# A vision tower on one core: first loads issued from two queues, a base product in three passes, and a low-rank product as a 64-row tile next to a 32-row product

## The chip, the cores and the metric

The kernel runs on one core of one Trainium2 chip. Five instruction streams matter here, each executed in its own order: PE (TensorE, the matrix products, with PEld for its weight loads), DVE (VectorE), ACT (ScalarE), POOL (GpSimd) and SP (SyncE, which here only issues DMAs; ACT can issue some too). They are kept in step by semaphores that the kernel sets and waits for by hand. Matrix products write to eight PSUM banks, which DVE and ACT read. The metric is the device time of one execution in microseconds (us).

## The reference, cut to what matters

32 images of 96 x 96 x 3 are cut into 36 patches of 768 numbers each (1152 tokens in all), and five layers follow, all of width 256, each added to the running sum `h`:

```python
h = patchify(x) @ W_proj.T + b_proj + pos_emb               # 36 tokens an image, pos_emb is [36, 256]
h = h + causal_linear_attention(layernorm(h))               # 16 heads of 16, cumulative sums over an image
h = h + lora_ffn(layernorm(h))
h = h + causal_softmax_attention(layernorm(h))              # one head of 256
h = h + token_shift_ffn(layernorm(h))                       # mixes in the token before, sigmoid gate, relu**2

def lora_ffn(x):
    base   = x @ base_w.T + base_b
    gating = softmax(x @ router_w.T + router_b).astype(bfloat16)      # 8 experts
    mid    = x @ lora_A                                               # rank 8
    return base + 2.0 * einsum("bsr,erd,bse->bsd", mid, lora_B, gating)
```

## The kernel before, in words

**Tiles.** The 1152 tokens are nine tiles of 128 rows; a step `name:i` works on tile `i`. The linear attention works on eleven units of three (the last of two) images, in six groups. Each engine runs a list of steps that is written out as a string (`PE_ORDER`, `ACT_ORDER`, `DVE_ORDER`, `POOL_ORDER`); in `PE_ORDER` the digits behind `@` are the PSUM banks of the step. Nothing reorders the steps at run time, so a step whose input is late holds up everything behind it on its engine.

**Products.** A plain float32 product is one `matmul` and stands in the trace as two PE instructions. Where an operand is split, a value is kept as a high part (`_hi`, type float32r) and the rest (`_lo`), and `product3` makes the product in three passes, hi x hi, hi x lo and lo x hi, one PE instruction each. The patch projection (`tok`) and the q, k, v products are made so; the other products are plain.

**The start.** SP issues all loads: three pieces of `W_proj` and of the first image tile in turn, the bias row, the second tile, two reads of the position table into `h`, four small vectors (`vecs`), the attention weights and so on. ACT issues one transfer, which writes five copies of the position table to a buffer `posrep` in DRAM; tiles of `h` are then read from there (`load_pos`), and POOL adds the projection's bias to each (`pb`). ACT splits off the high parts (`first`, `wh`, `xh`), DVE or POOL the low parts (`first`, `wl`, `xl`). DVE's `bias` step needs `vecs`. POOL also builds nine masks for the softmax attention (`maskadd`), all early.

**A tile's way.** `tok` (PE), `hF` (DVE adds `h`), `st0`, `mv0` (DVE statistics), `rs0` (POOL, three small instructions), `xa0` (ACT normalises), `tr0` (PE transposes), `ch` (ACT copies and makes the high part), `cl` (DVE low part), then `k`, `q`, `v`, `S`, `den`, `bc`, `av` and `wo` of the linear attention. The second layer norm ends in `tr1` and `c1`, which copies the transposed tile to `xn1T`; `ffn:i` multiplies it by `wcat` (base weight, router and lora_A side by side, 272 columns). From its logits come the gate, `z`, the transpose `zt` and the copy `zc`; `lo:i` adds the low-rank product to the bank of `ffn:i`. Then `h2`, the third norm (`tr2`, `c2`), `ga`, `vv`, `sc`, `pt`, `pc` and `pv:i`, the product of the probabilities of tile `i` with the values: a tile attends to the last 32 tokens of the tile before it (TAIL) and to its own 128. The fourth norm ends in `tr3`; `xd`, `xr`, `xk`, `rk`, `kr`, `out` and a store follow.

Of the kernel before, what the change touches and what calls it, by code (L numbers as in the profile page):

```python
# [63 lines left out]
tr0:2@7 S:0@0124 tr0:3@5 k:1.0@3 k:1.1@7 q:1.0@6 q:1.1@0 av:0@1 bc:0@2435 tok:4@7 v:2@6 v:3@0 den:1@7 S:1@6234 tok:5@5
tr0:4@0 bc:1@7126 av:1@3 k:2.0@4 k:2.1@5 q:2.0@0 q:2.1@1 wo:0@2 S:2@6734 tok:6@5 tok:7@2 tr0:5@0 S:3@1673 tr1:0@4
den:2@5 av:2@2 k:3.0@0 k:3.1@4 v:4@1 wo:1@6 bc:2@5237 av:3@0 q:3.0@4 q:3.1@2 tr0:6@3 wo:2@5 v:5@7 ffn:0@0 S:4@6452
tok:8@1 tr1:1@4 tr1:2@6 den:3@2 zt:0@5 av:4@4 tr0:7@6 lo:0 bc:3@3752 v:6@4 k:4.0@6 k:4.1@0 S:5@1235 wo:3@7 q:4.0@4
tr2:0@6 q:4.1@0 tr0:8@1 v:7@2 av:5@3 ffn:1@5 v:8@4 den:4@0 k:5.0@3 k:5.1@1 ga:0@6 vv:0@7 wo:4@2 zt:1@0 bc:4@3671
tr1:3@4 lo:1 ffn:2@0 S:6@2136 sc:0@7 q:5.0@5 q:5.1@4 tr1:4@1 v:9@2 av:6@3 S:7@6514 den:5@7 v:10@3 ffn:3@2 zt:2@5
tr2:1@6 pt:0@7 lo:2 ga:1@5 pv:0@6 vv:1@7 av:7@1 bc:5@4056 zt:3@7 wo:5@1 lo:3 tr2:2@7 sc:1@3 S:8@1045 tr3:0@6 ga:2@2  # L70
vv:2@7 pt:1@3 S:9@6012 tr1:5@7 av:8@4 pv:1@5 tr2:3@3 sc:2@7 wo:6@0 ga:3@6 vv:3@4 pt:2@3 av:9@1 S:10@2576 pv:2@4
ffn:4@3 tr3:1@0 sc:3@1 tr1:6@2 av:10@5 ffn:5@6 wo:7@7 pt:3@4 zt:4@0 ffn:6@1 pv:3@2 lo:4 wo:8@5 zt:5@4 tr3:2@0 rk:0@7
# [1097 lines left out]
```

## Time and profile before

| | |
|---|---|
| median of 3 runs | 180.82 us (180.7 to 182.84) |
| the profiled execution: its own time, its span | 179.51 us, 177.7 us |
| PE busy | 164.8 us, 93% of the span |
| DVE, POOL, ACT busy | 118.7, 107.0 and 103.7 us |
| DMA traffic | 10.66 MB, nearly all in the first 35 us |

The span runs from the first instruction to the last; the execution's own time is 1.81 us longer. PE's matmuls overlap, so a single one's duration is longer than what it adds: the cost of a step is read from the start of one group to the start of the next, or from the chain of waits.

### The profile page before, as it was taken

To read this page: it belongs to the slowest core of one execution; us is meant where nothing else is said; L and a number is where in the kernel's file an instruction comes from. 1 tells how busy PE (TensorE), PEld (TensorE's weight loads), DVE (VectorE), ACT (ScalarE), POOL (GpSimd) and SP (SyncE) were. 2 spreads that over 40 slices of the span, in tenths; PEclk is the share of its full clock that TensorE was granted. 3 is DMA by queue.
4 is the path that set the end of the run, shared out by engine and by line. 5 is a ranking of instruction groups with operands and counts; after the bars stand their busy time and mean duration, and the time that the engine had idled before them with its cause. 6 is when DMAs were issued, how large, how long until landed. Compare 5 with 4: busy or idle time off the path is not lost.

```text
span 177.7 us, 4558 instructions
## 1 busy us (share of the span) xinstructions
PE 164.8 (93%) x1612; PEld 143.7 (81%) x1612; DVE 118.7 (67%) x375; ACT 103.7 (58%) x298; POOL 107.0 (60%) x239
## 2 busy tenths in 40 slices
...
DMA packets 9824, 10.66 MB, mean 60 GB/s; under 512 B 1925, under 2 KB 8773, under 8 KB 9797
## 3 DMA queue, kind: packets, MB, share of 16 engines
...
q8 instruction: 13, 0.21, 0.5%
...
## 4 chain that ended last, share of the span: by engine, by line
PE 84%; SPq 3%; POOL 3%; DMA 3%; issue 2%; DVE 1%; ACT 1%; ACTq 0%; POOLq 0%; DVEq 0%
PE bank L496 39%; PE bank L491 23%; PE bank L607 5%; PE bank L566 5%; PE bank L532 5%; DMA h<-posrep 3%; PE bank L647 2%; PE bank L593 2%; SPq L307 2%; POOL h L408 1%; PE bank L581 1%; PE bank L679 1%; POOL x_lo L412 1%; SPq L309 1%; PE bank L641 1%
## 5 line engine op out<-in xcount | busy, mean ns | idle before, releaser
L419 POOL TENSOR_SCALAR ln_ve<-ln_mv 128x1 f32<-128x1 f32 x36 | 8.4, 233 | 37.4 <-DVE ln_mv L963 35.7
L773 ACT ACTIVATE ln_xn<-h,ln_nb,ln_rs 128x256 f32<-128x256 f32 x36 | 21.5, 597 | 10.3 <-POOL ln_nb L425 10.1
L1021 DVE TENSOR_TENSOR S<-bank,mask 108x432 f32<-108x432 f32 (+1 forms) x44 | 23.3, 583 | 1.8 <-PE bank L566 1.4
L422 POOL TENSOR_TENSOR ln_rs<-ln_ve,mhalf 128x1 f32<-128x1 f32 x36 | 20.9, 581 | 3.0
L491 PE MATMUL bank<-wp_hi,x_hi 128*128 128x256 f32 x48 | 16.0, 332 | 3.0 <-DVE x_lo L945 2.3
L491 PE MATMUL bank<-wp_hi,x_lo 128*128 128x256 f32 x48 | 15.2, 316 | 0.0
L491 PE MATMUL bank<-wp_lo,x_hi 128*128 128x256 f32 x48 | 15.1, 315 | 0.0
L957 DVE BATCH_NORM_STATS2 ln_st<-h 128x6 f32<-128x256 f32 x36 | 14.7, 419 | 0.3
L491 PEld LDWEIGHTS bank<-wp_hi,x_hi 128*128 128x128 f32 x48 | 10.7, 222 | 4.5 <-DVE x_lo L945 2.6
L532 PE MATMUL bank<-ident,ln_xn 128*128 128x128 f32 x72 | 13.8, 280 | 0.0
L412 POOL TENSOR_TENSOR x_lo<-xT,x_hi 128x768 fp32r<-128x768 f32 x7 | 12.8, 1834 | 0.0
L425 POOL TENSOR_SCALAR ln_nb<-ln_mv,ln_rs 128x1 f32<-128x1 f32 x36 | 10.3, 285 | 3.5
L723 ACT ACTIVATE x_hi<-xT 128x768 fp32r<-128x768 f32 (+1 forms) x11 | 8.0, 725 | 7.6 <-DMA xT<-in_x_dram 7.6
L1109 DVE SCALAR_TENSOR_TENSOR xr<-xd,rm,kx 128x128 f32<-128x128 f32 x18 | 6.4, 397 | 8.4 <-POOL xd L459 5.4
L532 PEld LDWEIGHTS bank<-ident,ln_xn 128*128 128x128 f32 x72 | 8.8, 142 | 2.9 <-issue 1.3
L491 PEld LDWEIGHTS bank<-wp_lo,x_hi 128*128 128x128 f32 x48 | 10.8, 225 | 0.0
L491 PEld LDWEIGHTS bank<-wp_hi,x_lo 128*128 128x128 f32 x48 | 10.7, 224 | 0.0
L566 PE MATMUL bank<-qs,kx 32*108 32x216 f32 (+1 forms) x176 | 10.7, 357 | 0.0
L607 PE MATMUL bank<-S,vpad 108*32 108x108 f32 (+1 forms) x352 | 10.2, 256 | 0.0
L401 POOL TENSOR_SCALAR_AFFINE_SELECT maskadd<-maskadd 128x144 f32<-128x144 f32 (+9 forms) x25 | 8.0, 319 | 3.6
L815 ACT ACTIVATE qs<-qT,parity 128x216 f32<-128x216 f32 (+2 forms) x24 | 9.1, 443 | 1.5 <-DVE qT L988 1.5
L496 PE MATMUL bank<-wcat,xn1T 128*128 128x272 f32 x36 | 9.9, 398 | 0.0
...
## 6 DMA issues: line engine op xcount, KB each, us to landing
...
out_dram<-o_sb SPq DMA_DIRECT2D x9, 128.0 KB, 1.7
S<-in_L_tok_W_proj_dram SPq DMA_DIRECT2D x3, 256.0 KB, 4.5
...
xT<-in_x_dram SPq DMA_DIRECT2D x3, 128.0 KB, 4.2
...
h<-posrep SPq DMA_DIRECT2D x2, 128.0 KB, 4.7
```

Of the source, the lines that this page charges most:

```text
L412: nc.gpsimd.tensor_tensor(x_lo[:, i % 2, :, :], xT[:, i % NX, :, :], x_hi[:, i % 2, :, :].bitcast(F32), ALU.subtract).then_inc(s["x_lo_poo ...
L422: nc.gpsimd.tensor_tensor(L.rs[:, i:i + 1], L.ve[:, i:i + 1], mhalf[:, :], ALU.pow).then_inc(L.rstd_done, 1)
L425: nc.gpsimd.tensor_scalar(L.nb[:, i:i + 1], L.mv[:, i, 0:1], L.rs[:, i:i + 1], -1.0, ALU.mult, ALU.mult).then_inc(L.rstd_done, 1)
L491: ins = nc.tensor.matmul(out_ap, lhs, rhs, start=(n == 0), stop=(n == len(terms) - 1))
L496: ins = nc.tensor.matmul(out_ap, lhs, rhs, start=(n == 0), stop=(n == len(pairs) - 1))
L532: ins = nc.tensor.transpose(o[:, k * P:(k + 1) * P], L.xn[:, i % 2, k * P:(k + 1) * P], ident[:, :])
L566: ins = nc.tensor.matmul(o[j][0:t, f * 2 * t:(f + 1) * 2 * t].rearrange("p (e t) -> p e t", e=2), kx[32 * j:32 * j + 32, f, 1 + UO[u]:1 + ...
L607: ins = nc.tensor.matmul(o[32 * j:32 * j + 32, f * t:(f + 1) * t], vpad[0:t, u % 3, 4 * f + j, 32 * e:32 * e + 32], S[0:t, u % 2, j, 2 * f ...
L773: nc.scalar.activation(L.xn[:, i % 2, :], h[:, i, :], ACT.Identity, bias=L.nb[:, i:i + 1], scale=L.rs[:, i:i + 1]).then_inc(L.xn_done, 1)
L815: ins = nc.scalar.activation(qs[:, g % 2, f, e, 0:w], qT[:, g % 2, f, 0:w], ACT.Copy, scale=parity[:, e:e + 1])
L957: nc.vector.bn_stats(ln[n].st[:, i, :], h[:, i, :]).then_inc(ln[n].stats_done, 1)
L1021: nc.vector.tensor_tensor(S[0:t, u % 2, j, :, 0:t], bank[BANK[f"S:{u}"][j]][0:t, 0:4 * t].rearrange("p (h t) -> p h t", h=4), mask01[0:t, ...
```

## The change

**The first loads.** The three pieces of `W_proj` are issued from ACT, ahead of all its work, and the pieces of the first image tile from SP. The position table (36 x 256) and the bias are loaded into SBUF (into a part of `o_sb`, not yet used), POOL adds them once (`table`), and SP writes the sum five times to `posrep`; `pb` is gone. `hF` reads `h` as `load_pos` left it.

**The masks.** `maskadd` keeps three tiles instead of nine; those of tiles 3 to 8 are built later, each after the mask three tiles back was used.

**The base product in three passes.** `c1` writes a high part `xn1_hi`, a new DVE step `d1` the low part; a new ACT step `chi` and a new DVE step `clo` split `wcat` once, and `ffn` uses `product3`. `wcat` itself is loaded into the space of `xd` and `xk`.

**The low-rank product.** `lo:i` reads only the 64 rows of `zT` and `loraB` that hold data (the other 64 are zero) and is given the tile position (0, 0). For `i` from 3 to 8 it also issues the tail part of `pv:i-2`, 32 rows at the tile position (96, 0), into a bank of its own; `pv:1` to `pv:6` are left with their own 128 rows.

All four order strings are new. In `PE_ORDER`, `tok:3` stands ahead of the first transposes instead of between `k:0` and `q:0`.

```diff
-spread:@0 tok:0@1 tok:1@2 tok:2@3 tr0:0@4 tr0:1@5 k:0.0@6 k:0.1@7 tok:3@0 q:0.0@1 q:0.1@2 v:0@4 v:1@5 gm:@6 den:0@3
+spread:@0 tok:0@1 tok:1@2 tok:2@3 tok:3@4 tr0:0@5 tr0:1@6 k:0.0@7 k:0.1@0 q:0.0@1 tr0:2@2 q:0.1@3 v:0@4 v:1@5 gm:@6
...
+        for i in range(1, NT - PAIR):
+            BANK[f"pv:{i}"] = BANK[f"lo:{i + PAIR}"]
...
-            for p in range(PIECES):
+            def load_x0(p):
                 c = slice(p * CP, (p + 1) * CP)
-                sp.dma_start(wp_raw[:, c, :], a["L0_tok_W_proj"].rearrange("(c p) e -> p c e", p=P)[:, c, :]
-                             ).then_inc(wp_loaded[p], 16)
                 sp.dma_start(xT[:, 0, c, :], a["x"][0:P, c, :]).then_inc(x0_loaded[p], 16)
-            load_row(bproj, "L0_tok_b_proj", "bproj_loaded")
+
+            load_x0(0)
+            sp.dma_start(postab, a["L0_tok_pos_emb"]).then_inc(s["table_loaded"], 16)
+            v = a["L0_tok_b_proj"].rearrange("(o n) -> o n", o=1)
+            sp.dma_start(bproj, v.to_broadcast([NTOK, E])).then_inc(s["table_loaded"], 16)
+            load_x0(1)
+            load_x0(2)
             load_x(1)
+            load_w(SPLIT[0], w_raw[SPLIT[0]], w_loaded[SPLIT[0]])
+            load_w(SPLIT[1], w_raw[SPLIT[1]], w_loaded[SPLIT[1]])
+            sp.wait_ge(s["table_ready"], 1)
+            sp.dma_start(posrep.rearrange("(o r) e -> r o e", o=5),
+                         postab.rearrange("r (o e) -> r o e", o=1).to_broadcast([NTOK, 5, E])
+                         ).then_inc(s["pos_repeated"], 16)
+            load_x(2)
+            load_w(SPLIT[2], w_raw[SPLIT[2]], w_loaded[SPLIT[2]])
             load_pos(0, 0, "pos_loaded")
             load_pos(1, 1, "pos_loaded")
+            load_next_x(3)
             with nc.allow_non_contiguous_dma("per-feature vectors, four bytes a partition"):
...
+            def table_step():
+
+                pool.wait_ge(s["table_loaded"], 32)
+                nc.gpsimd.tensor_tensor(postab, postab, bproj, ALU.add).then_inc(s["table_ready"], 1)
...
-                m, first = maskadd[:, i, :], i * P - TAIL
+                m, first = maskadd[:, i % 3, :], i * P - TAIL
+                if i >= 3:
+                    pool.wait_ge(s["nmax_ready"], i - 2)
...
-                pe.wait_ge(s["cat_loaded"], 16)
-                pe.wait_ge(ln[1].xnT_ready, i + 1)
-                product(o[:, 0:NCAT], [(xn1T[:, i % 2, k, :], wcat[:, k, :]) for k in range(KT)]
-                        ).then_inc(s["ffn_mm"], 1)
+                pe.wait_ge(s["cat_lo_ready"], 1)
+                pe.wait_ge(s["xn1_lo_ready"], i + 1)
+                product3(o[:, 0:NCAT], [((xn1_hi[:, i % 2, k, :], xn1_lo[:, i % 2, k, :]),
+                                         (wcat_hi[:, k, :], wcat_lo[:, k, :])) for k in range(KT)]
+                         ).then_inc(s["ffn_mm"], 1)
...
-                nc.tensor.matmul(o[:, 0:E], zT[:, i % 2, :], loraB[:, :], start=False, stop=True,
-                                 skip_group_check=True).then_inc(s["lora_mm"], 1)
+                j = i - PAIR
+                if j > 0:
+                    t = take(f"lo:{i}", s["h3_ready"], j + 1)
+                    pe.wait_ge(s["probT_ready"], j + 1)
+                    pe.wait_ge(s["v1_ready"], j)
+                nc.tensor.matmul(o[:, 0:E], zT[0:NE * R, i % 2, :], loraB[0:NE * R, :], start=False, stop=True,
+                                 tile_position=(0, 0), skip_group_check=True).then_inc(s["lora_mm"], 1)
+                if j > 0:
+                    nc.tensor.matmul(t[:, 0:E], probT[P - TAIL:P, j % 2, 0, :], v1[P - TAIL:P, (j - 1) % 3, :],
+                                     start=True, stop=False, tile_position=(P - TAIL, 0), skip_group_check=True)
...
+                if paired:
+
+                    nc.tensor.matmul(o[:, 0:E], probT[:, i % 2, 1, :], v1[:, i % 3, :], start=False, stop=True,
+                                     skip_group_check=True).then_inc(s["pv_mm"], 1)
+                    return
...
-            nc.scalar.dma_start(posrep.rearrange("(o r) e -> o r e", o=5),
-                                a["L0_tok_pos_emb"].rearrange("(o r) e -> o r e", o=1).to_broadcast([5, NTOK, E])
-                                ).then_inc(s["pos_repeated"], 16)
+            for p in range(PIECES):
+                c = slice(p * CP, (p + 1) * CP)
+                nc.scalar.dma_start(wp_raw[:, c, :], a["L0_tok_W_proj"].rearrange("(c p) e -> p c e", p=P)[:, c, :]
+                                    ).then_inc(wp_loaded[p], 16)
...
-                dve.wait_ge(s["pos_ready"], i + 1)
+                dve.wait_ge(s["pos_loaded" if i < 2 else "later_pos_loaded"], 32)
...
+            def xn1_lo_step(i):
+                dve.wait_ge(ln[1].xnT_ready, i + 1)
+                if i >= 2:
+                    dve.wait_ge(s["ffn_mm"], i - 1)
+                nc.vector.tensor_tensor(xn1_lo[:, i % 2, :, :],
+                                        bank[BANK[f"tr1:{i}"][0]][:, 0:KT * P].rearrange("p (k t) -> p k t", k=KT),
+                                        xn1_hi[:, i % 2, :, :].bitcast(F32), ALU.subtract
+                                        ).then_inc(s["xn1_lo_ready"], 1)
```

Three places show how the order moves. First the queue of SP near its start, before, from the last piece of `W_proj` (it lands in a part of the tile `S`) to the first attention weight; `xT` is an image tile, `h<-posrep` the position rows:

```order
L307 DMA S<-in_L0_tok_W_proj_dram 128x2x256
L309 DMA xT<-in_x_dram 128x256
L295 DMA rows<-in_L0_tok_b_proj_dram 128x256
L282 DMA xT<-in_x_dram 128x768
L301 DMA h<-posrep 128x256 x2
L316 DMA vecs<-in_L0_attn_bq_dram 128x2x1
L316 DMA vecs<-in_L0_attn_bk_dram 128x2x1
L316 DMA vecs<-in_L1_ffn_mu_r_dram 128x2x1
L316 DMA vecs<-in_L1_ffn_mu_k_dram 128x2x1
L291 DMA S<-in_L0_attn_Wk_dram 128x2x256
```

The image tile and the position rows stand ahead of the small vectors, and those ahead of the attention weights. The same queue after, from the position table and the bias (both land in `o_sb`) to the first of the small vectors:

```order
L322 DMA o_sb<-in_L0_tok_pos_emb_dram 36x256
L324 DMA o_sb<-in_L0_tok_b_proj_dram 36x256
L319 DMA xT<-in_x_dram 128x256 x2
L294 DMA xT<-in_x_dram 128x768
L303 DMA S<-in_L0_attn_Wk_dram 128x2x256
L303 DMA S<-in_L0_attn_Wq_dram 128x2x256
L331 DMA posrep<-o_sb 36x5x256
L294 DMA xT<-in_x_dram 128x768
L303 DMA S<-in_L0_attn_Wv_dram 128x2x256
L313 DMA h<-posrep 128x256 x2
L294 DMA xT<-in_x_dram 128x768
L341 DMA vecs<-in_L0_attn_bq_dram 128x2x1
```

The small vectors have moved behind the write of `posrep`, behind the reads of it, which wait for that write, and behind the fourth image tile; the attention weights and the third image tile have moved ahead.

Second, DVE around `bias` (the rows from `restart` to `parity`) and the first `hF` (`h<-bank1`), before:

```order
L937 TENSOR_SCALAR bq1<-vecs 128x2
L941 TENSOR_REDUCE parity<-headmask 128x2
L925 TENSOR_TENSOR L0_attn_Wk_lo<-S,L0_attn_Wk_hi 128x512
L925 TENSOR_TENSOR L0_attn_Wq_lo<-S,L0_attn_Wq_hi 128x512
L951 TENSOR_TENSOR h<-bank1,h 128x256
L951 TENSOR_TENSOR h<-bank2,h 128x256
```

`bias` is done ahead of two attention weights, and those ahead of `hF:0`. The same place after:

```order
L967 TENSOR_TENSOR L0_attn_Wq_lo<-S,L0_attn_Wq_hi 128x512
L967 TENSOR_TENSOR L0_attn_Wv_lo<-S,L0_attn_Wv_hi 128x512
L972 MEMSET restart 128x6
L974 TENSOR_SCALAR bk1<-vecs 128x2
L975 TENSOR_SCALAR nbk<-vecs 128x2
L976 TENSOR_SCALAR nbq<-vecs 128x2
L977 TENSOR_SCALAR rm1<-vecs 128x2
L978 TENSOR_SCALAR km1<-vecs 128x2
L979 TENSOR_SCALAR bq1<-vecs 128x2
L983 TENSOR_REDUCE parity<-headmask 128x2
L993 TENSOR_TENSOR h<-bank1,h 128x256
L993 TENSOR_TENSOR h<-bank2,h 128x256
```

All three weights now come first, and `bias` stands directly ahead of `hF:0`.

Third, PE in the middle of the program, before, where `pv:3` (bank2) and `lo:4` (bank3) stand:

```order
L496 MATMUL bank1<-wcat,xn1T 128x272 x2
L496 MATMUL bank2<-v1,probT 128x256 x2
L647 MATMUL bank3<-loraB,zT 128x256
L496 MATMUL bank5<-L0_attn_Wo_T,attnT 128x256 x2
L641 MATMUL bank4<-ident,z 128x128
```

`pv:3` is two products of 128 rows in a row, and `lo:4` one by itself. After, where `lo:5`, `lo:6`, `pv:3` (bank5) and `pv:4` (bank0) stand:

```order
L518 MATMUL bank4<-L1_attn_Vw_T,xn2T 128x256 x2
L675 MATMUL bank3<-loraB,zT 128x256
L678 MATMUL bank5<-v1,probT 128x256
L518 MATMUL bank7<-L1_attn_Vw_T,xn2T 128x256 x2
L675 MATMUL bank1<-loraB,zT 128x256
L678 MATMUL bank0<-v1,probT 128x256
L554 MATMUL bank2<-ident,ln1_xn 128x128 x2
L720 MATMUL bank5<-v1,probT 128x256
L720 MATMUL bank0<-v1,probT 128x256
```

The first product of `pv` has moved up to directly behind `lo` of the tile two further on (L678 behind L675), and what is left of `pv` is one product (L720).

## Rows read from the trace of the kernel before

**Rows 1.** Two stretches: busy of PE, PEld, DVE, ACT, POOL, PEclk, DMA share, GB/s:

```profile
0.00:23.90 23.90, 14.49 (x60) 12.69 (x60) 12.12 (x32) 10.64 (x18) 18.06 (x52) 1.00 0.83 245
23.90:172.40 148.50, 148.33 (x1545) 129.97 (x1546) 105.35 (x341) 92.12 (x277) 88.18 (x188) 1.00 0.09 30
```

**Rows 2.** The chain that ended last, near the start (start us, us, what):

```profile
6.99 5.16 DMA h<-posrep
...
12.21 2.13 POOL h L408 x2
...
16.65 1.83 POOL x_lo L412
18.52 4.21 PE bank L491 x18
...
23.91 6.51 PE bank L491 x54
```

**Rows 3.** Timeline of SP's queue, first 20 us:

```profile
2.88 2.13 SPq L307 DMA_DIRECT2D S<-in_L_tok_W_proj_dram  x1
...
6.51 0.91 SPq L301 DMA_DIRECT2D h<-posrep  x2
...
9.44 0.47 SPq L316 DMA_DIRECT2D vecs<-in_L_ffn_mu_k_dram  x1
...
10.98 0.47 SPq L282 DMA_DIRECT2D xT<-in_x_dram  x1
```

**Rows 4.** Timeline of ACT, first 17 us:

```profile
0.80 1.29 ACTq L718 DMA_DIRECT2D posrep<-in_L_tok_pos_emb_dram  x1
...
15.72 0.84 ACT L723 ACTIVATE x_hi<-xT 128x768 fp32r<-128x768 f32 x1 [0.74 <-DMA xT<-in_x_dram]
16.52 0.63 ACT L723 ACTIVATE L_attn_Wv_hi<-S 128x512 fp32r<-128x512 f32 x1
```

**Rows 5.** DMA issues: KB each, median us from issue to landing:

```profile
out_dram<-o_sb SPq DMA_DIRECT2D x9, 128.0 KB, 1.7
...
h<-posrep SPq DMA_DIRECT2D x2, 128.0 KB, 4.7
...
S<-in_L_attn_Wv_dram SPq DMA_DIRECT2D x1, 256.0 KB, 5.0
...
vecs<-in_L_attn_bq_dram SPq DMA_DIRECT2D x1, 1.0 KB, 3.5
```

**Rows 6.** Timeline of DVE and ACT between 13 and 22 us:

```profile
13.69 0.84 DVE L932 TENSOR_SCALAR bk<-vecs 128x2 f32<-128x2 f32 x1
...
14.83 0.70 DVE L925 TENSOR_TENSOR L_attn_Wk_lo<-S,L_attn_Wk_hi 128x512 fp32r<-128x512 f32 x1
...
16.06 0.41 DVE L951 TENSOR_TENSOR h<-bank,h 128x256 f32<-128x256 f32 x1
...
19.32 0.17 DVE L963 BATCH_NORM_AGGREGATE ln_mv<-ln_st 128x2 f32<-128x6 f32 x1
...
21.15 0.59 ACT L773 ACTIVATE ln_xn<-h,ln_nb,ln_rs 128x256 f32<-128x256 f32 x1
```

**Rows 7.** The chain that ended last, single steps in the unbroken stretch:

```profile
67.00 0.92 PE bank L496 x4
...
104.40 0.43 PE bank L647 x2
```

**Rows 8.** Timeline of PE round steps on part of the rows:

```profile
67.85 1.00 PE L566 MATMUL bank<-qs,kx 32*108 32x216 f32 x16
68.78 0.39 PE L491 MATMUL bank<-wp_hi,x_hi 128*128 128x256 f32 x1
69.00 0.28 PE L491 MATMUL bank<-wp_lo,x_hi 128*128 128x256 f32 x1
...
73.31 0.60 PE L647 MATMUL bank<-loraB,zT 128*128 128x256 f32 x2
73.84 0.67 PE L593 MATMUL bank<-rden,spread 32*128 32x54 f32 x16
```

More of the change, by code:

```diff
@@ L44 @@
 TAIL = 32
+PAIR = 2
 PIECES = 3
@@ L62 @@
 PE_ORDER = """
-spread:@0 tok:0@1 tok:1@2 tok:2@3 tr0:0@4 tr0:1@5 k:0.0@6 k:0.1@7 tok:3@0 q:0.0@1 q:0.1@2 v:0@4 v:1@5 gm:@6 den:0@3
[L64 to L72, printed above, removed]
@@ new lines @@
+tr0:3@7 k:1.0@0 k:1.1@1 q:1.0@3 q:1.1@4 den:0@2 S:0@5670 v:2@1 v:3@2 tok:4@3 bc:0@5640 den:1@7 av:0@1 S:1@3045 tok:5@6
+tr0:4@7 bc:1@1203 av:1@4 k:2.0@5 k:2.1@6 wo:0@7 q:2.0@0 q:2.1@1 S:2@2345 v:4@6 tok:6@7 tr0:5@0 tok:7@2 tr1:0@3 den:2@1
+S:3@4576 k:3.0@0 k:3.1@2 q:3.0@3 tr0:6@1 q:3.1@4 av:2@5 av:3@6 v:5@7 wo:1@0 bc:2@2354 ffn:0@1 tr0:7@7 den:3@0 S:4@2345
+wo:2@6 tr1:1@0 k:4.0@7 k:4.1@2 q:4.0@3 q:4.1@4 zt:0@5 av:4@0 ffn:1@7 lo:0 wo:3@6 bc:3@2530 tok:8@4 tr1:2@1 zt:1@6
+S:5@0235 tr2:0@4 lo:1 den:4@6 tr1:3@1 ga:0@4 ffn:2@0 sc:0@2 tr0:8@3 av:5@5 v:6@4 pt:0@7 v:7@1 zt:2@2 wo:4@6 lo:2
@@ new lines @@
+bc:4@5374 tr2:1@2 v:8@1 k:5.0@6 ga:1@0 S:6@3457 tr1:4@2 sc:1@1 tr2:2@6 k:5.1@0 q:5.0@3 ga:2@4 pt:1@6 S:7@1572 sc:2@0
+av:6@4 q:5.1@6 S:8@3150 pt:2@2 av:7@7 vv:0@4 den:5@6 ffn:3@1 pv:0@3 wo:5@4 bc:5@0576 av:8@2 ffn:4@3 zt:3@4 wo:6@0
+vv:1@5 lo:3@6 tr1:5@7 zt:4@2 pv:1 v:9@4 lo:4@0 v:10@5 tr1:6@1 tr3:0@2 vv:2@7 tr2:3@6 S:9@4352 pv:2 ga:3@7 tr3:1@1
+tr2:4@6 ffn:5@3 sc:3@4 ga:4@7 S:10@1256 av:9@0 pt:3@4 sc:4@7 ffn:6@1 av:10@2 wo:7@4 pt:4@5 wo:8@6 zt:5@7 zt:6@0
+tr3:2@2 vv:3@4 lo:5@5 vv:4@7 lo:6@0 tr1:7@2 pv:3 pv:4 rk:0@6 tr1:8@4 tr2:5@3 ffn:7@7 rk:1@1 tr2:6@2 ga:5@5 tr3:3@0
@@ L77 @@
+zt:7@6 ga:6@3 ffn:8@4 sc:5@2 sc:6@1 tr3:4@5 vv:5@3 pt:5@6 vv:6@2 pt:6@0 lo:7@1 zt:8@3 out:0@6 lo:8@5 pv:5 pv:6 out:1@2
+rk:2@0 rk:3@3 tr2:7@7 out:2@4 tr2:8@6 ga:7@2 vv:7@1 ga:8@5 sc:7@0 tr3:5@7 sc:8@4 tr3:6@3 vv:8@6 pt:7@2 out:3@1 pt:8@5
+pv:7@0 pv:8@7 rk:4@4 rk:5@3 out:4@6 tr3:7@2 tr3:8@1 rk:6@5 out:5@0 out:6@7 rk:7@4 rk:8@6 out:7@3 out:8@2
 """
 ACT_ORDER = """
-spread: first:0 first:1 first:2 xh:1 wh:0 wh:1 xh:2 wh:2 xh:3 xa0:0 xa0:1 ch:0 ch:1 ka:0.0 lora2: ka:0.1 qa:0.0 qa:0.1
-sp:0.0 sp:0.1 xa0:2 wvhalf: xa0:3 ch:2 gcp: ch:3 xh:4 ka:1.0 ka:1.1 qa:1.0 qa:1.1 sp:1.0 xh:5 sp:1.1 rb:0 xh:6 xa0:4
@@ L157, in vit_tower_kernel @@
         wT = {n: sb(n + "_T", [P, KT, E]) for n in WHOLE}
-        wcat = sb("wcat", [P, KT, NCAT])
+        wcat_hi, wcat_lo = [sb(n, [P, KT, NCAT], F32R) for n in ("wcat_hi", "wcat_lo")]
         G = sb("G", [P, KT, E])
```

117 lines of the change are left out of this document (60 added, 57 removed).

## The prediction, on record before the changed kernel ran

> **What bounds the kernel now.** Read the busy time by stretches first [rows 1]: from 23.9 to 172.4 us PE is busy for 148.33 of 148.50 us, while DVE has 105, ACT 92 and POOL 88. In that stretch only what PE executes counts, or a wait that PE does not have now; a lighter DVE or POOL there is worth nothing. Ahead of it PE has 14.5 of 23.9 us, so the start is the other place where time can be won. The chain of waits says what the start hangs on [rows 2]: the position rows arrive at 12.15 us, POOL adds the bias to them for 2.13 us, builds another mask and then makes the low part of the third image tile (16.65, 1.83 us), and only then `tok:2` runs (18.52); `k:0.0` opens the unbroken stretch at 23.91. The same rows show TensorE's two levels: the 18 passes of `tok:2` take 4.2 us, a little over 0.21 us each, which is 256 columns at 1.2 GHz, and the 54 passes from 23.91 on take 0.12 us each, which fits 2.4 GHz. The granted clock reads 1.00 in both stretches [rows 1], so it is the spacing of the passes that tells. The last steps behind 172.4 us are left as they were.
>
> I make the sum against the span of the profiled execution, 177.7 us. Its own time is 1.81 us more, 179.51, and the median of the runs is 180.82, 0.73% above that. A result counts as no change within 2%, about what a measurement of this kernel can tell.
>
> **The start.** Two chains have to meet at `k:0.0`, and both are walked through the new order of SP, POOL, ACT and DVE.
>
> The first is the position rows and `hF:0`. Table and bias are issued at about 1.8 us; loads of this size land 3.5 to 4.7 us after their issue [rows 5], so at about 5.9. POOL's one addition takes half of 2.13 us [rows 2], to 7.0. SP then issues the write of `posrep`. The trace has no such write; a store from SBUF lands after 1.7 us, a read of these rows in the loaded queue after 4.7 [rows 5], so 8.7 to 11.7; I take the middle, 10.2. SP waits all that time, and behind it stand the two reads (0.91 us), an image tile (0.47) and four small vectors, the last of them issued 2.0 us after the reads ended [rows 3]: 13.6. They land 3.5 us later [rows 5], at 17.1. That matters because DVE's `bias` now stands directly ahead of `hF:0`; it takes 1.1 us (13.69 to 14.83) [rows 6], so `hF:0` starts at 18.2, where it started at 16.06 before. Two `hF` and two statistics at about 0.4 us each lead to `mv0:0` at 19.7, and from there to the end of the normalising step are 2.4 us (19.32 to 21.74) [rows 6]: `tr0:0` can start at 22.1.
>
> The second is the image tiles. The third one is issued behind that write, at 7.5; from issue to use it took 4.7 us (10.98 to 15.72) [rows 3, 4], so 12.2. The last attention weight is issued half a microsecond later, lands after 5.0 [rows 5], at 13.0, and ACT splits it first (0.63), then the tile (0.84) [rows 4]: 14.5. POOL's 1.83 us [rows 2] end at 16.3, since no mask or bias stands ahead of it any more. `tok:2` runs there for 4.0 us, and `tok:3` directly behind it for 4.0 at the low level or 18 x 0.12 = 2.2 at the high one: 22.5 or 24.3. Here the low level is likely to end on the way, as two tiles run without a pause; before, it ended only behind the whole of `tok:2` [rows 2].
>
> From the end of `tok:2` to `k:0.0` were 1.2 us before (22.73 to 23.91) [rows 2]. So `k:0.0` comes at 23.3 by the first chain, at 23.7 or 25.5 by the second; I take 24.1, with 23.0 and 25.5 as ends. That looks like no gain, but `tok:3` (2.2 us) stood behind 23.91 and now stands ahead. The start gives 23.91 + 2.2 - 24.1 = **2.0 us** (0.6 to 3.1). The three `W_proj` pieces cost ACT some issue time; its one issue took 1.29 us and SP's third piece 2.13 [rows 3, 4]. Three issues of the first kind would hold ACT's first piece 2.6 us longer than before; the third tile, which arrives at 12.2, leaves ACT room for that, and without this cover `k:0.0` would come later by as much.
>
> **The base product.** `ffn:i` was two plain products of 272 columns, 0.92 us [rows 7]. Six passes at 0.12 x 272/256 are 0.77. Nine tiles: **-1.4 us**. The new `d1` (nine subtractions of about 0.4 us, like `hF` [rows 6]) and the splits of `wcat` go to DVE and ACT, which are free for 43 and 56 us of the stretch [rows 1]; the order keeps at least 3.1 us of PE's work between `tr1:i` and `ffn:i`, against about 1.1 us for `c1` and `d1`. If that cover were gone, each tile would cost up to 0.4 us.
>
> **The low-rank product.** A plain product of 256 columns costs 0.43 us [rows 7], both for `lo` and for the first half of `pv`. What part-array steps do is in [rows 8]. `S` has eight products of 216 columns on 32 rows each; one by one they would take 8 x 0.43 x 216/256 = 2.9 us, they take 0.93 (67.85 to 68.78), so products on different rows do run side by side. But going over to part of the array costs: `lo` ahead of such a step takes 0.53 (73.31 to 73.84) instead of 0.43, and the first pass behind one 0.22 (68.78 to 69.00) instead of 0.12. That is 0.10 us at each border. `lo` had no border before; now each has two.
> If 64 rows and 32 rows run side by side, a pair costs 0.10 + 0.43 + 0.10 = 0.63 against 0.86: six times -0.23. The three `lo` without a partner cost 0.20 more each, and two of them share a border with `den` or `bc`: -1.4 + 0.6 - 0.2 = **-1.0 us**. If they run one after the other, with a border between them, a pair costs 1.16, six times +0.30, and the sum is +2.2. No row has two sizes beside each other, so both ends stay open; I take side by side, because the nearest row, `S`, does that with four row groups.
> The Trainium skill speaks against it: TensorEngine Tiling (Array Packing), Key Properties, lists 64-row and 32-row tilings as different modes and says that changing the mode, not just the tile, drains the TensorE. No row here has such a change; that a border costs at all agrees. By that rule it is the second sum, +2.2 instead of -1.0.
>
> **The order.** PE had 0.2 us of waits in its stretch [rows 1]. A new order with the same slack would keep that; I allow **+0.4 us** (0 to 2) for waits at `lo`, `ffn` and the last `out` steps.
>
> **Sum.** 177.7 - 2.0 - 1.4 - 1.0 + 0.4 = 173.7; with 1.81 it is 175.5, and 0.73% more on the scale of the median: **176.8 us**, 2.2% faster.
>
> **The rivals.**
> *One after the other.* The 32-row product waits until the 64-row one has left. The sum is 3.2 us worse: 176.9, so 180.0 us. For it: the borders of 0.10 us, which show that the array is not shared freely between forms. Against: `S`.
> *New waits in the unbroken stretch.* `lo:i` now also waits for the copy `pc:i-2`, the values, and its partner's bank, and PE executes in order, so all of PE's steps queue behind it. ACT, which makes the copy, is busy for 62% of the stretch [rows 1] and in order too. Between `pt:5` and `lo:7` the order leaves only 1.1 us of PE's work, for `pt:6` and `lo:8` 1.6, for the others 3.7 and more; a copy of 128 x 256 with its hand-overs needs about 0.7. The point from which it decides is 0.7 us of waiting at each of the six pairs, some 4.5 us beyond the sum: that eats the whole gain. At 1 us each, without the 0.4 allowed above, it is 179.3, so 182.4 us, slower than before.
> *A better start.* SP's third piece sat 2.13 us in its queue [rows 3], and the first 23.9 us move data at 245 GB/s with the DMA engines at 0.83 [rows 1]. With fewer stalls every arrival above could be 2 us earlier, `k:0.0` at 22.0: 174.7 us.
> *No better start.* Everything lands as late as before, since SP now waits for a round trip through DRAM that it did not wait for; `k:0.0` at 26.1: 178.8 us.
>
> **How the numbers follow.** Side by side with the start as walked through: 0.45, and by itself 175.0 to 178.4 us (the start's ends and the order's). One after the other: 0.27. New waits: 0.10. Better start: 0.10. No better start: 0.08. More than 2% faster means below 177.2: most of the first case (0.28), the better start (0.10) and a little of the others (0.06), 0.44. Slower than 184.4: 0.08, from the waits and from combinations. The rest, 0.48, lies within 2%. The range 173.2 to 181.6 goes from a good start to one after the other with its own spread, and leaves out the waits and the far ends.
>
> **What the changed profile would show.** The start: `hF:0` near 18, `k:0.0` near 24 with four `tok` ahead of it. The base product: six passes at about 0.13 us. The low-rank pair: `lo` and its partner starting within some tens of ns of each other, and 0.6 us from the start of the pair to the next full step; one after the other would show 0.4 to 0.5 us between their starts and over 1 us in all. The new waits would show as idle of PE ended by ACT at `lo`. I would be wrong mostly through the two sizes on the array, and through `hF:0`, where a chain of five hand-overs was added up from single rows.

## The result, and the profile of the changed kernel

The changed kernel takes **187.12 us** (median of 4 runs, 186.87 to 187.99) against 180.76 of the kernel before (179.04 to 182.84): a ratio of 1.0427, 95% interval 1.0376 to 1.0477. It is 4.3% slower, where 176.8 us was forecast. This ratio, like those below, leaves out executions more than 1.5% above the fastest of their kernel. The profiled execution has a span of 185.6 us against 177.7, 7.9 us more. Two places in the profile hold nearly all of it.

The first is the start. Windows of the changed kernel, columns as in [rows 1], with the granted clock third from the end:

```profile
0.00:20.00 20.00, 11.53 (x67) 10.72 (x68) 12.23 (x28) 8.60 (x14) 11.32 (x34) 1.00 0.68 203
20.00:25.00 5.00, 1.90 (x13) 1.22 (x11) 0.85 (x5) 1.47 (x3) 3.53 (x8) 0.90 1.06 337
25.00:30.00 5.00, 3.45 (x16) 3.45 (x17) 3.61 (x10) 2.94 (x8) 3.32 (x7) 0.50 1.10 349
30.00:35.00 5.00, 5.00 (x26) 4.95 (x27) 2.49 (x9) 3.39 (x12) 1.54 (x3) 0.58 0.47 177
35.00:40.00 5.00, 5.00 (x61) 4.65 (x63) 2.35 (x7) 3.83 (x10) 0.28 (x1) 1.00 0.00 0
```

PE has only 1.9 us of work between 20 and 25 us, and behind that pause the granted clock is at 0.50, the 1.2 GHz level, until a little after 34 us (0.58 is the mean of a window in which it rises). The chain that ended last says what made the pause; it can be set beside that of the kernel before [rows 2]:

```profile
6.55 4.96 DMA posrep<-o_sb
...
16.80 0.43 SPq L313
...
17.27 7.13 DMA h<-posrep
...
24.50 0.43 DVE h L993
...
26.17 0.34 DVE xn_lo L1011
...
26.55 4.09 PE bank L513 x18
```

SP waits for the write of the repeated table (landed at 11.5), issues the two early position rows, an image tile, four vectors, four rows, and only then, at 16.80, the position rows of tiles 2 to 8. They land at 24.4. The last row shows the price of the clock: 18 passes of `k` and `q` in 4.09 us, 0.23 us each, where 54 passes took 6.51 us, 0.12 us each, before [rows 2]. DVE's timeline and one step of ACT, with the idle time ahead of an instruction in brackets (compare [rows 6]), show who waits for the rows:

```profile
18.75 0.76 DVE L993 TENSOR_TENSOR h<-bank,h 128x256 f32<-128x256 f32 x2
19.42 0.74 DVE L999 BATCH_NORM_STATS2 ln_st<-h 128x6 f32<-128x256 f32 x2
20.08 0.30 DVE L1005 BATCH_NORM_AGGREGATE ln_mv<-ln_st 128x2 f32<-128x6 f32 x2
23.46 0.36 ACT L761 ACTIVATE xn_hi<-bank 128x256 fp32r<-128x256 f32 x1
24.50 0.42 DVE L993 TENSOR_TENSOR h<-bank,h 128x256 f32<-128x256 f32 x1 [4.11 <-DMA h<-posrep]
...
26.09 0.41 DVE L1011 TENSOR_TENSOR xn_lo<-bank,xn_hi 128x256 fp32r<-128x256 f32 x1
```

The instruction at 24.50 is `hF:2`. The one at 26.09 is `cl:0`, the last thing that `k:0.0` needs; it belongs to tile 0, whose own data were complete at 23.8, when ACT's copy `ch:0` ended (23.46 and 0.36 us). PE's waits name the same place (us in total, times, longest):

```profile
PE bank L554 <- ACT ln_xn L815: 2.6, 3, 1.3
PE bank L513 <- DVE xn_lo L1011: 2.5, 1, 2.5
```

The second place is the low-rank pair. PE's timeline at `vv`, `lo:3`, its 32-row partner and `tr1` (compare [rows 7, 8]):

```profile
113.54 1.03 PE L518 MATMUL bank<-L_attn_Vw_T,xn2T 128*128 128x256 f32 x4
114.49 0.70 PE L675 MATMUL bank<-loraB,zT 64*128 64x256 f32 x2
115.12 0.69 PE L678 MATMUL bank<-v,probT 32*128 32x256 f32 x2
115.75 0.44 PE L554 MATMUL bank<-ident,ln_xn 128*128 128x128 f32 x2
```

The two start 0.63 us apart, not some tens of ns, and the next full step starts 1.26 us after the first. The step ahead of them takes 0.95 from start to start, where four such passes take 0.86.

To compare kernels I use four starts on PE's timeline: A, the first pass of `k:0.0`; B, the first `den`; C, the first pass of `ffn:0`; D, the first pass of the last `out`. From D to the end of the span it is 4.1 to 4.2 us in every kernel, and from B to C 31.6 to 31.7 in all those with the changed order. The kernel before has other steps between these points (`tok:3` behind A, for one), so its stretches can't be set beside those of the others one by one. Ratios are to the kernel before on the same chip, with 95% intervals.

| kernel | ratio | A | B | C to D |
|---|---|---|---|---|
| before | 1 | 23.91 | 32.08 | 106.68 |
| changed | 1.0427 (1.0376 to 1.0477) | 26.55 | 39.20 | 110.55 |
| c1_again | 1.0364 (1.0307 to 1.0421) | 25.42 | 38.31 | 110.55 |
| e1_plain_lowrank | 1.0129 (1.0075 to 1.0183) | 24.86 | 37.12 | 106.54 |
| e2_tail64 | 1.0235 (1.0175 to 1.0295) | 24.41 | 38.04 | 107.01 |
| e3_pos_early | 1.0349 (1.0263 to 1.0434) | 27.70 | 36.79 | 110.55 |
| e4_fill | 1.0236 (1.0185 to 1.0288) | 26.72 | 35.70 | 110.55 |
| e5_cl0 | 1.0281 (1.0221 to 1.0342) | 24.48 | 36.89 | 110.53 |
| e6_plain_base | one execution | 24.43 | 38.16 | 111.99 |
| e7_mended | 1.0052 (1.0014 to 1.0089) | 22.32 | 35.57 | 106.98 |
| e8_mended_plain | 1.0024 (0.9988 to 1.0059) | 22.55 | 37.38 | 106.55 |
| e9_best | 0.9757 (0.9708 to 0.9806) | 22.81 | 35.07 | 106.54 |
| e10_pair_only | 0.9764 (0.9705 to 0.9823) | 23.16 | 32.24 | 106.25 |
| e11_both32 | one execution | 24.60 | 36.88 | 106.85 |

C to D repeats to 0.02 us between programs and chips, so it prices the products far more finely than the times do; the start varies by about 2 us. Six programs have the start exactly as changed (changed, c1_again, e1, e2, e6 and e11): A lies between 24.41 and 26.55 in them and B between 36.88 and 39.20, and the write of `posrep`, issued at 6.5 to 6.7 in all of them, let SP go on between 9.8 and 11.5.

### The profile page after: what moved, and what is told of

It is laid out like the page before. It is cut to its first block, busy times and chain, and to the rows that moved or that the text cites. A ratio compares the mean times of both kernels' runs of the same rounds, so it can differ in the third digit from the quotient of the medians.

```text
span 185.6 us, 4585 instructions
## 1 busy us (share of the span) xinstructions
PE 167.8 (90%) x1630; PEld 143.8 (77%) x1630; DVE 125.1 (67%) x385; ACT 104.4 (56%) x299; POOL 99.8 (54%) x231
## 3 DMA queue, kind: packets, MB, share of 16 engines
q1 hardware_dynamic: 9120, 9.53, 16.3%
## 4 chain that ended last, share of the span: by engine, by line
PE 72%; DMA 7%; POOL 6%; DVE 4%; issue 4%; SPq 3%; ACT 3%; ACTq 0%; POOLq 0%; DVEq 0%
PE bank L518 30%; PE bank L513 18%; PE bank L629 5%; PE bank L554 4%; PE bank L588 4%; DMA h<-posrep 4%; PE bank L675 3%; DMA posrep<-o_sb 3%; PE bank L678 2%; PE bank L615 2%; PE bank L720 2%; PE bank L710 1%; SPq L341 1%; POOL x_lo L434 1%; SPq L307 1%
## 5 line engine op out<-in xcount | busy, mean ns | idle before, releaser
L1077 DVE TENSOR_TENSOR S<-bank,mask 108x432 f32<-108x432 f32 (+1 forms) x44 | 23.3, 582 | 1.8 <-PE bank L588 1.7
L513 PE MATMUL bank<-wp_hi,x_hi 128*128 128x256 f32 x48 | 14.4, 301 | 1.6 <-POOL x_lo L434 1.3
L466 POOL TENSOR_TENSOR qk<-qT,kcum 128x216 f32<-128x216 f32 (+2 forms) x12 | 7.2, 601 | 13.8 <-DVE qT L1044 12.8
L513 PE MATMUL bank<-wp_lo,x_hi 128*128 128x256 f32 x48 | 13.9, 289 | 0.0
L513 PE MATMUL bank<-wp_hi,x_lo 128*128 128x256 f32 x48 | 13.8, 288 | 0.0
L488 POOL TENSOR_TENSOR o_sb<-rt,h 128x256 f32<-128x256 f32 x8 | 5.9, 732 | 10.8 <-DVE rt L1174 10.8
L513 PEld LDWEIGHTS bank<-wp_hi,x_hi 128*128 128x128 f32 x48 | 9.5, 199 | 2.4 <-POOL x_lo L434 1.8
L1165 DVE SCALAR_TENSOR_TENSOR xr<-xdk,rm,kx 128x128 f32<-128x128 f32 x18 | 7.5, 455 | 4.1 <-POOL xdk L481 3.2
L761 ACT ACTIVATE xn_hi<-bank 128x256 fp32r<-128x256 f32 x18 | 6.7, 374 | 5.8 <-PE bank L554 5.8
L1052 DVE TENSOR_TENSOR_SCAN kcum<-restart,kx 128x216 f32<-128x216 f32 (+2 forms) x12 | 9.8, 814 | 0.2
L518 PE MATMUL bank<-L_ffn_W_v_T,kact 128*128 128x256 f32 x36 | 9.4, 384 | 0.6 <-ACT kact L932 0.6
```

What stands on the lines that cost most here:

```text
L513: ins = nc.tensor.matmul(out_ap, lhs, rhs, start=(n == 0), stop=(n == len(terms) - 1))
L518: ins = nc.tensor.matmul(out_ap, lhs, rhs, start=(n == 0), stop=(n == len(pairs) - 1))
L1052: nc.vector.tensor_tensor_scan(kcum[:, g % 2, f, 0:w], restart[:, 0:w], kx[:, f, 1 + GO[g]:1 + GO[g] + w], 0.0, ALU.mult, ALU.add).then_in ...
L1077: nc.vector.tensor_tensor(S[0:t, u % 2, j, :, 0:t], bank[BANK[f"S:{u}"][j]][0:t, 0:4 * t].rearrange("p (h t) -> p h t", h=4), mask01[0:t, ...
```

## The experiments

**The low-rank part.** First, both products as they were:

```diff
-  matmul(o, zT[0:NE * R, ...], loraB[0:NE * R, :], tile_position=(0, 0), ...)
-  if j > 0: matmul(t, probT[P - TAIL:P, j % 2, 0, :], v1[P - TAIL:P, ...], tile_position=(P - TAIL, 0), ...)
+  matmul(o, zT[:, i % 2, :], loraB[:, :], ...)          # and pv:i with both its products
```

> The changed kernel with the low-rank part put back: lo:i is one product on 128 rows, pv:i two of them, all else as changed. Theory, the 64-row and the 32-row product run one after the other with a border each: lo takes 0.63 us from its start to the next step, the older tile's tail another 0.62, where plain products take 0.43; 1.4 us over nine lo, 1.0 us over the pv parts, and up to 1.0 us of borders that stand on the step ahead. 187.1 falls to 184.2 us (183.7 to 184.8). Rival, the waits of PE around these steps hide the difference: 186.5 us or more.

Measured: 1.0129. C to D falls from 110.55 to 106.54: the pair as it stands costs **4.0 us**, more than the 2.9 worked out from its rows: from start to start `lo` and `pv` themselves account for 3.0 us of it, the steps around them for the rest. The rest of the gain in time is an earlier A and B, within their variation. The rival, that waits around these steps hide the difference, is out.

Then the tail on 64 rows:

```diff
-  probT[P - TAIL:P, ...], v1[P - TAIL:P, ...], tile_position=(P - TAIL, 0)
+  probT[P - 64:P, ...],   v1[P - 64:P, ...],   tile_position=(P - 64, 0)
```

> The changed kernel with the tail product on 64 rows (64 to 127) in place of 32 (96 to 127); the 32 rows added have probabilities of zero, so the sum is the same. Theory, what keeps the pair apart is that the two tiles have different heights: two tiles of 64 rows start together, the pair takes 0.6 us in place of 1.25, six times, and 187.1 falls to 183.5 us (183 to 184.5). Rival, two products of this kind never overlap, whatever their height, or only borders cost: both starts stay 0.6 us apart and the time stays at 187.1 (186.5 to 187.7).

Measured: 1.0235, where the changed kernel has 1.0427: 1.9%, or 3.4 us, less. C to D is 107.01, 3.5 us less. PE's timeline of the same pair in this run:

```profile
112.37 1.03 PE L518 MATMUL bank<-L_attn_Vw_T,xn2T 128*128 128x256 f32 x4
113.32 0.48 PE L675 MATMUL bank<-loraB,zT 64*128 64x256 f32 x1
113.33 0.48 PE L678 MATMUL bank<-v,probT 64*128 64x256 f32 x1
113.64 0.38 PE L675 MATMUL bank<-loraB,zT 64*128 64x256 f32 x1
113.65 0.38 PE L678 MATMUL bank<-v,probT 64*128 64x256 f32 x1
113.96 0.44 PE L554 MATMUL bank<-ident,ln_xn 128*128 128x128 f32 x2
```

The passes of the two products alternate, 0.01 us apart, and the pair is over in 0.64 us. More rows, less time. That could also be the place of the tail and not its height, so the last run left the tail at 32 rows in its place and made the low-rank product as small (it leaves half of the rank out):

```diff
-  zT[0:NE * R, i % 2, :], loraB[0:NE * R, :], tile_position=(0, 0)
+  zT[0:TAIL, i % 2, :],   loraB[0:TAIL, :],   tile_position=(0, 0)
```

> The changed kernel with the low-rank product on the first 32 of its 64 rows (the other half of the rank is left out of the sum), at the same place (0, 0); the tail stays on 32 rows at (96, 0). Theory, only the heights have to agree: the two start within 10 ns of each other, and from the first ffn to PE's last step it is 107.0 us as with two tiles of 64 rows, in place of 110.55. Rival, it is the place of the tail, or that its accumulation begins while the other's ends, that keeps them apart: 0.6 us between the starts and 110.55.

```profile
112.01 0.48 PE L675 MATMUL bank<-loraB,zT 32*128 32x256 f32 x1
112.02 0.48 PE L678 MATMUL bank<-v,probT 32*128 32x256 f32 x1
112.33 0.37 PE L675 MATMUL bank<-loraB,zT 32*128 32x256 f32 x1
112.34 0.37 PE L678 MATMUL bank<-v,probT 32*128 32x256 f32 x1
```

C to D is 106.85. Two heights, 64 and 32, ran one after the other; two equal ones, at the same places, side by side. The Trainium skill, TensorEngine Tiling (Array Packing), Key Properties, says that a change of mode, not of tile, drains the TensorE; these runs agree (0.63 us between the starts with two heights, 0.01 with one).

**The start.** The control:

> The changed kernel once more, unchanged, so that the next ones have it on the same chip. Both theories: 4.3% above the kernel before (3.8 to 4.8%). Its profile also shows how far the first arrivals vary: the second piece of the first image tile was ready for DVE at 8.85 us in one program and at 7.4 to 7.6 in two others whose start is the same.

Measured: 1.0364, just under the interval expected; the two intervals of the changed kernel overlap. Then one word in DVE's order:

```diff
-  ... mv0:0 mv0:1 hF:2 st0:2 hF:3 mv0:2 st0:3 cl:0 mv0:3 ...
+  ... mv0:0 mv0:1 cl:0 hF:2 st0:2 hF:3 mv0:2 st0:3 mv0:3 ...
```

> The changed kernel with one word moved in DVE's order: cl:0 stands ahead of hF:2 in place of behind st0:3. No load and no other engine is touched. Theory, k:0.0 waits for cl:0, and that for hF:2 and hF:3 ahead of it in DVE's queue, not for data of its own: k:0.0 then starts 0.5 us behind the copy ch:0 in place of 2.7 us, and 2.2 us of the 7.9 lost come back (1.5 to 2.5); TensorE still idles long enough for the granted clock to fall. Rival, k:0.0 merely begins earlier and PE waits for tr0:2 instead, which needs the same rows: under 0.7 us.

Measured: 1.0281, with an interval that overlaps the control's, and B at 36.89 against 38.31: 1.4 us, but 36.89 is also what the earliest of the six programs with the unmended start reaches. So the times don't decide between the 2.2 us expected and the rival's 0.7. The trace does say what held tile 0:

```profile
23.61 0.36 ACT L761 ACTIVATE xn_hi<-bank 128x256 fp32r<-128x256 f32 x1
...
24.01 0.42 DVE L1011 TENSOR_TENSOR xn_lo<-bank,xn_hi 128x256 fp32r<-128x256 f32 x1 [3.45 <-ACT xn_hi L761]
```

`cl:0` waited for its own copy alone, and `k:0.0` followed at 24.48, 0.5 us behind the copy's end, where those six have 1.3 to 2.7 us. So it was the queue and not the data of tile 0 that held it, and by that difference it cost `k:0.0` 0.7 to 2.2 us. PE did not wait for `tr0:2` behind it, as the rival had it; but the clock fell here too (0.55 in 25 to 30 us).

Next the loads, with DVE's order as changed:

```diff
+  load_pos(2, 8, ...); load_pos(3, 7, ...)   # behind the four vectors
   load_next_x(3)                             # was ahead of the vectors
   (four rows)
-  load_pos(2, 8, ...); load_pos(3, 7, ...)
```

> The changed kernel with one change in SP's order: the two reads of the position rows of tiles 2 to 8 are issued behind the four small vectors, ahead of the fourth image tile and the four rows, at about 14.4 us in place of 16.8. Theory, hF:2 holds DVE's queue and with it the low part of tile 0 until these rows land: they land at 22 in place of 24.4, k:0.0 starts at 24.3 in place of 26.5, and the time falls by 2.2 us to 184.9 (184 to 185.5); if TensorE's granted clock then stays at its high level for the first k and q products, by up to 3 us more, 182. Rival, the data arrive when the traffic lets them, whatever the order: they land at 24 as before, 186.5 to 187.5 us.

Measured: 1.0349, no gain clear of the noise. The rival's reason was not it either: the rows did land early, `hF:2` ran at 18.22. The fourth image tile, now behind them, landed late: ACT had waited 5.79 us for it at 19.35, `tok:3` was over only at 26.1, and DVE stood waiting in `hF:3` in place of `hF:2`:

```profile
18.22 0.42 DVE L993 TENSOR_TENSOR h<-bank,h 128x256 f32<-128x256 f32 x1 [0.65 <-DMA h<-posrep]
...
26.38 0.42 DVE L993 TENSOR_TENSOR h<-bank,h 128x256 f32<-128x256 f32 x1 [7.28 <-PE bank L513]
...
27.22 0.42 DVE L1011 TENSOR_TENSOR xn_lo<-bank,xn_hi 128x256 fp32r<-128x256 f32 x1
```

I had not seen that tile 3 is what `tok:3` reads. The experiment shows the same mechanism with another load at its end.

What the pause costs besides itself was measured by filling it. Nothing arrives earlier by these passes, and what they write is overwritten:

```diff
+  def fill(o, count):
+      for c in range(count):
+          nc.tensor.matmul(o[:, 0:E], x_hi[:, 1, c % KC, :], wp_hi[:, c % KC, :], start=True, stop=True)
   # 9 ahead of tr0:0, 9 ahead of tr0:1, 21 ahead of k:0.0
```

> The changed kernel with 39 extra single passes of TensorE (128 rows, 256 columns) put into its idle time between tok:3 and k:0.0: 9 ahead of tr0:0, 9 ahead of tr0:1, 21 ahead of k:0.0, into banks that the next step overwrites. Nothing arrives earlier by it. Theory, the idle time let the granted clock fall to half and the passes of k:0, q:0 and the first v cost 0.21 us each in place of 0.11 to 0.12: with the idle time filled the clock stays at 1.00 there, k:0.0 still starts near 26.6, and 2.5 to 3.4 us come back, 184.2 us (183.7 to 185). Rival, in these 8 us PE would only wait for ACT and DVE in place of running slowly: 186.5 to 187.5 us.

Measured: 1.0236. A stays at 26.72, and from A to B it is 8.98 us in place of 12.65: **3.7 us** for useless work. The 8.98 is not peculiar to the filling: the two other programs whose clock was at 1.00 from A to B, e3_pos_early and e10_pair_only below, took 9.09 and 9.08. The windows of this run, with 1.00 in the place of 0.90, 0.50 and 0.58:

```profile
20.00:25.00 5.00, 4.67 (x40) 4.47 (x39) 1.61 (x7) 1.47 (x3) 3.55 (x8) 1.00 1.00 319
25.00:30.00 5.00, 5.00 (x46) 5.00 (x46) 3.85 (x12) 3.81 (x11) 3.17 (x7) 1.00 1.10 342
30.00:35.00 5.00, 5.00 (x39) 4.74 (x38) 2.37 (x9) 4.84 (x14) 1.54 (x3) 1.00 0.52 200
```

**The base product.** Two plain products, on the high parts alone (the low parts are left out of the sum), in the place of the six passes:

```diff
-  product3(o, [((xn1_hi, xn1_lo), (wcat_hi, wcat_lo)) ...])
+  product(o, [(xn1_hi.bitcast(F32), wcat_hi.bitcast(F32)) ...])
```

> The changed kernel with the base product as two plain products again, on the high parts alone, so the low parts are left out of the sum; the splits and subtractions stay. It prices the passes. Prediction: 9 times 0.15, 1.4 us from the first ffn to PE's last step, 110.55 becomes 111.9. Theory from the rows, the first of the six passes behind a plain step takes 0.21 to 0.23 us in place of 0.12 and part of the steps lose a border: 0.7 us, 111.2 to 111.3. Rival, nothing is won: 110.5.

Measured: C to D 111.99, so the three passes win **1.44 us** in this order. The prediction's 1.4 was met and my later doubt (0.7) was wrong: the first pass does take 0.22, and the six take 0.87 to the next start, not 0.77; but a plain product in this order takes 0.98, not 0.92, and the steps behind it pay as well.

**Mending it.** The start so that nothing late stands ahead in a queue, first with the 64-row pair, then with plain products:

```diff
 SP:   load_next_x(3)
+      load_pos(2, 8, ...); load_pos(3, 7, ...)
       (four vectors, four rows)
-      load_pos(2, 8, ...); load_pos(3, 7, ...)
 DVE: -wl:2 bias: hF:0 hF:1 st0:0 st0:1 mv0:0 mv0:1 hF:2 st0:2 hF:3 mv0:2 st0:3 cl:0 mv0:3 clo: cl:1
      +wl:2 hF:0 hF:1 st0:0 st0:1 mv0:0 mv0:1 bias: hF:2 st0:2 mv0:2 hF:3 st0:3 cl:0 mv0:3 cl:1 ... qf:0.1 clo:
 ACT: -ch:0 chi: lora2: ch:1 ...
      +ch:0 ch:1 ... sp:0.1 chi: lora2: ...
```

> The changed kernel with its two faults mended: the tail product on 64 rows, and a start in which nothing that arrives late stands ahead in a queue. SP issues the later position rows directly behind the fourth image tile, DVE runs the bias steps behind mv0:1 in place of ahead of hF:0, and the split of the ffn weights goes behind the first features on ACT and DVE. Theory: hF:0 starts at 15 in place of 18.75, k:0.0 at 22.2 in place of 26.55 without a pause of PE of over 1.5 us between, the granted clock stays at 1.00 there, and against the run with the 64-row tail alone (1.0235 of the kernel before) some 6 us come back: 0.99 of the kernel before (0.975 to 1.0). Rival, PE then waits for the weights and position rows that arrive until 28, and under half of it comes back: 1.005 or more.

> The same mended start with plain low-rank and tail products in place of the pair. Theory, borders eat what a pair of equal height wins: a pair costs 0.63 and 0.10 on the step ahead against 0.86, and the three lo without a partner 0.63 and 0.10 against 0.43 to 0.53; six times -0.13 and three times +0.25 is 0.0: within 0.5 us of the mended kernel with the 64-row pair. Rival, the pair is worth the 1.0 us of the prediction: 1 us slower than that.

Measured: 1.0052 and 1.0024. `k:0.0` is at 22.3 and 22.6, as worked out, `hF:0` even at 13.3. But the range of the first is missed, and the 1.005 of its rival met: three steps later PE waits 1.9 us for `tr0:2` (3.2 in the second run), the clock falls there, and B is at 35.6 and 37.4. POOL's timeline of the first shows the next one in the way, `hb:0`, ahead of `rs0:2`; it waits for a row of biases:

```profile
22.88 1.41 POOL L455 TENSOR_TENSOR h<-h,rows 128x256 f32<-128x256 f32 x2 [2.62 <-DMA rows<-in_L_ffn_router_b_dram]
24.38 0.22 POOL L441 TENSOR_SCALAR ln_ve<-ln_mv 128x1 f32<-128x1 f32 x1
```

The pair and the plain products are equal in time, and C to D is 0.43 better for the plain ones, within the 0.5 expected; the rival's 1.0 for the pair is out. So the next two take `hb` out of the way, and with it `gm` on PE, `clo` on DVE and the weight steps that stood ahead of ACT's copies:

```diff
 POOL: -rs0:0 rs0:1 hb:0 hb:1 rs0:2 rs0:3 hb:2
       +rs0:0 rs0:1 rs0:2 rs0:3 hb:0 hb:1 hb:2
 PE:   -v:1 gm: tr0:3 k:1.0
       +v:1 tr0:3 gm: k:1.0
 ACT:  -qa:0.0 qa:0.1 ch:2 xa0:3 sp:0.0 sp:0.1 chi: lora2: wvhalf: gcp: ch:3 ka:1.0 ...
       +qa:0.0 ch:2 xa0:3 qa:0.1 sp:0.0 sp:0.1 ch:3 gcp: ka:1.0 ... qa:1.1 chi: lora2: wvhalf:
 DVE:  clo: goes behind mk:0.1
```

> The mended start with plain low-rank and tail products, and its next late steps taken out of the queues as well: on POOL rs0:2 and rs0:3 stand ahead of hb:0 and hb:1, which wait for a row of biases until 22.9 us; PE runs tr0:3 ahead of gm, which waits for two weights; on ACT the copies ch:2 and ch:3 no longer stand behind the halving of a weight that lands near 31. Theory: PE has work from 19 us on with no pause over 1 us, the granted clock stays at 1.00, the first den starts at 31.5 to 33 us in place of 39.2, and from there on nothing changes (138.2 us to the last step of PE): a span of 174 to 175.5, 175.5 to 177.3 us, 0.975 to 0.985 of the kernel before. Rival, the weights and tiles that land until 28 to 31 us hold PE, and den starts at 35 or later as in the first mended version: 1.0.

> The same start, with the 64-row pair, and the three lo without a partner as plain products on 128 rows. Theory of borders: from the first ffn to PE's last step were 106.55 us with plain products and 106.98 with the pair; the three lone lo on 64 rows cost 0.39, 0.20 and 0.20 more than plain ones, so 106.2 here: the pair by itself wins 0.35 us, 0.06 each, not the 1.0 of the prediction. Rival, the pair costs as much as it saves and the lone lo little: 106.8 to 107.0. In time, equal to the version with plain products within what can be measured.

Measured: 175.70 us, **0.9757** (0.9708 to 0.9806), with plain products, and 175.59, 0.9764 (0.9705 to 0.9823), with the pair where it is one: both, within the 0.975 to 0.985 expected of the first, beat both kernels, and they are equal to each other; whether they are over 2% faster than the kernel before, the intervals leave open. The windows of the second show the start:

```profile
20.00:25.00 5.00, 4.13 (x37) 3.90 (x35) 2.52 (x9) 2.58 (x7) 2.86 (x8) 1.00 1.04 259
25.00:30.00 5.00, 5.00 (x39) 4.79 (x39) 3.84 (x12) 4.01 (x14) 3.17 (x6) 1.00 1.07 364
30.00:35.00 5.00, 5.00 (x65) 4.44 (x64) 3.70 (x7) 4.81 (x13) 1.83 (x1) 1.00 0.17 67
```

B is at 32.24, 7 us ahead of the changed kernel, with the same loads. The start has little to spare, though. In the profiled execution of the first (179.23 us; another of its six took 178.55) no wait of PE behind 16 us was over 0.7 us, and yet the clock was at 0.50 from 24.2 to 31.0 us and B at 35.07; PE had been busy for 2.7 of the 4 us before. In that of the second the clock fell once too, behind a wait of 1.9 us, but was back by 19.3 us, ahead of A. The steps were moved together, so what each of them gave isn't shown. C to D is 106.25, as the borders gave it (106.2): a pair wins 0.05 us over plain products (0.29 for six).

## Why the prediction was wrong

**The start** failed in one step: "`k:0.0` comes at 23.3 by the first chain". Up to `tr0:0` that chain was right (worked out 22.1, measured 22.29; `hF:0` 18.2 and 18.75), with some luck: the write of the table landed at 11.5, at the late end of 8.7 to 11.7, and `bias` took 2.0 us, not 1.1, but the vectors landed sooner after their issue. The second was right up to the start of `tok:2` (16.45, worked out 16.3) and too late from there: the passes of the tiles were 0.12 us apart from 14 us on, so `tok:2` took 2.2 us, not 4.0, and `tok:3` was through by 21, not at 22.5 or 24.3. (The 4.21 us of `tok:2` before are 0.23 for each pass, not the 0.21 read there; little hangs on it.) From `tr0:0` on I took the 1.2 us of the kernel before, and did not ask what stands between in DVE's new order: `hF:2` and `hF:3`, ahead of `cl:0`, and the rows for them, which SP issued only behind four vectors and four bias rows (16.80) and which landed at 24.4. For SP and for DVE's `bias` the prediction did name what is queued ahead; here it did not. The step is shown by the traces of e5_cl0 and, with another load, of e3_pos_early; the times of these two alone would not show it.

The sum for it is -2.0 forecast and some +4 measured: A is 2.6 us later with 2.2 us of `tok:3` ahead of it (+0.4), and the low clock costs 3.7 (e4_fill). No term and no rival had a fall of the clock in it: the prediction let it rise in `tok:3` and did not ask whether it would stay. This is a term that was put at nothing, and the larger part of the start's error (3.7 of some 6 us).

**The low-rank pair** failed in the value taken: "I take side by side, because the nearest row, `S`, does that with four row groups". `S` has four tiles of one height; the pair has two heights. Forecast -1.0, the other end +2.2, measured +4.0 (e1_plain_lowrank; that the heights are what keeps the two apart, e2_tail64 and e11_both32 show). The rival *One after the other* was the right mechanism, and too cheap: a lone part-array product of 256 columns takes 0.63 to the next start, not 0.43, and a pair 1.26 with 0.10 on the step ahead, not 1.16. Even side by side the pair is worth +0.5 in all (107.01 against 106.54), not -1.0: it takes 0.64 and 0.10 ahead, and the three lone `lo` cost 0.7 together (106.98 against 106.25), where I had taken 0.4.

**The base product** was right in its amount, -1.4 forecast and -1.44 measured (e6_plain_base), and lucky in its parts: the six passes take 0.87, not 0.77, and the plain product that they replace 0.98 in the new order, not 0.92; the steps around them give the rest.

**The order**: +0.4 (0 to 2) forecast. PE idles 0.5 us between 60 and 80 us, 0.5 between 35 and 45, and 0.6 at the last `out` steps, 0.3 more than before: some +1.1 beside the 0.2 that the kernel before had. Within the range; no run tested these waits one by one.

Together +0.4 + 3.7 + 4.0 - 1.4 + 1.1 is 7.8 of the 7.9 us by which the spans differ. The order's +1.1 is read from PE's idle time, not measured by a run of its own. *New waits in the unbroken stretch* played no part at `lo`: PE's waits show none there. *No better start* (`k:0.0` at 26.1, 178.8 us) came nearest to the start as it was, by a round trip through DRAM that SP waits for, but without the clock. The 187.12 us lie above every rival, the slowest of which had 182.4.
